# alpha @ hw as three fp32r products of high and low parts, both behind the transposes of unit 4

## The diff under test

alpha's exponentials and the scaled hw are each split into a high part, rounded to fp32r by ScalarE, and a low part, the rest, by VectorE. Each graph's product is then high x high + high x low + low x high, added up in the bank. ScalarE gets one more copy a pair; VectorE one subtraction for alpha and one operation a graph for hw, which reads the bank again. The product of the first graph moves from ahead of the transposes of unit 4 to behind them, so that both products now lie between the transposes of units 4 and 5. The prologue's transposed weights use xs as scratch in place of hw.

```diff
--- before.py
+++ after.py
@@ -79,10 +79,13 @@
         hT1_lo = sb("hT1_lo", [P, C, PAIR, P], F32R)
         tT = sb("tT", [P, C, PAIR, P])
         alphaT = sb("alphaT", [P, PAIR, P])
+        alphaT_hi = sb("alphaT_hi", [P, PAIR, P], F32R)
+        alphaT_lo = sb("alphaT_lo", [P, PAIR, P], F32R)
         alpha_nmax = sb("alpha_nmax", [P, PAIR])
         alpha_sum = sb("alpha_sum", [P, PAIR])
         alpha_rsum = sb("alpha_rsum", [P, PAIR])
-        hw = sb("hw", [P, PAIR, D])
+        hw_hi = sb("hw_hi", [P, PAIR, D], F32R)
+        hw_lo = sb("hw_lo", [P, PAIR, D], F32R)
         v = sb("v", [P, PAIR, D])
         qT = sb("qT", [P, 2, PAIR, P])
         kT = sb("kT", [P, 2, PAIR, P])
@@ -155,6 +158,9 @@
         alpha_ready = sem("alpha_ready")
         hw_done = sem("hw_done")
         hw_ready = sem("hw_ready")
+        hw_split = sem("hw_split")
+        alpha_hi_ready = sem("alpha_hi_ready")
+        alpha_split = sem("alpha_split")
         ao_done = sem("ao_done")
         x1_ready = sem("x1_ready")
         xn1_ready = sem("xn1_ready")
@@ -188,7 +194,7 @@
 
 
         wT = [[xn1[:, 0], xn1[:, 1], v[:, 0], v[:, 1]],
-              [hw[:, 0], hw[:, 1]] + [tT[:, 2 * k:2 * k + 2].rearrange("p c b n -> p (c b n)") for k in range(2)]]
+              [xs[:, 1, 0], xs[:, 1, 1]] + [tT[:, 2 * k:2 * k + 2].rearrange("p c b n -> p (c b n)") for k in range(2)]]
 
 
         stage = [probs[:].rearrange("p s h k -> p s (h k)"), probsT[:].rearrange("p s h k -> p s (h k)")]
@@ -321,11 +327,13 @@
                                                 bias=alpha_nmax[:, b:b + 1],
                                                 accum_out=alpha_sum[:, b:b + 1])
                 last.then_inc(alpha_exp, 1)
+                wait(act, alpha_exp, n, 1, 1)
+                nc.scalar.activation(alphaT_hi[:], alphaT[:], ACT.Copy).then_inc(alpha_hi_ready, 1)
 
             def scale_hw(n, b):
                 wait(act, alpha_ready, n, 1, 1)
                 wait(act, hw_done, n, 2, b + 1)
-                nc.scalar.activation(hw[:, b], hw_bank[b][:], ACT.Copy,
+                nc.scalar.activation(hw_hi[:, b], hw_bank[b][:], ACT.Copy,
                                      scale=alpha_rsum[:, b:b + 1]).then_inc(hw_ready, 1)
 
             def relu_h1(n):
@@ -501,6 +509,18 @@
                 wait(dve, alpha_exp, n, 1, 1)
                 nc.vector.reciprocal(alpha_rsum[:], alpha_sum[:]).then_inc(alpha_ready, 1)
 
+            def alpha_lo(n):
+                wait(dve, alpha_hi_ready, n, 1, 1)
+                nc.vector.tensor_tensor(alphaT_lo[:], alphaT[:], alphaT_hi[:].bitcast(F32),
+                                        ALU.subtract).then_inc(alpha_split, 1)
+
+            def lo_hw(n, b):
+                wait(dve, alpha_ready, n, 1, 1)
+                wait(dve, hw_ready, n, 2, b + 1)
+                nc.vector.scalar_tensor_tensor(hw_lo[:, b], hw_bank[b][:], alpha_rsum[:, b:b + 1],
+                                               hw_hi[:, b].bitcast(F32), ALU.mult,
+                                               ALU.subtract).then_inc(hw_split, 1)
+
             def residual0(n, parity, b):
                 wait(dve, ao_done, n, 2, b + 1)
 
@@ -575,6 +595,9 @@
             split_lo_weight(6)
             mask_alpha(0)
             alpha_sums(0)
+            alpha_lo(0)
+            lo_hw(0, 0)
+            lo_hw(0, 1)
             residual0(0, 0, 0)
             graph_stats(1, 0, xs[:, 0], 0)
             residual0(0, 0, 1)
@@ -607,8 +630,13 @@
                 mask_scores(g, parity, 4)
                 if more:
                     alpha_sums(n)
+                    alpha_lo(n)
                 mask_scores(g, parity, 5)
+                if more:
+                    lo_hw(n, 0)
                 normalise(g, 4)
+                if more:
+                    lo_hw(n, 1)
                 normalise(g, 5)
                 if more:
                     residual0(n, 1 - parity, 0)
@@ -713,8 +741,12 @@
 
             def alpha_hw(n, b):
 
-                wait(pe, hw_ready, n, 2, b + 1)
-                nc.tensor.matmul(hw_bank[b][:], alphaT[:, b], hw[:, b], start=True, stop=True).then_inc(ao_done, 1)
+                wait(pe, alpha_split, n, 1, 1)
+                wait(pe, hw_split, n, 2, b + 1)
+                nc.tensor.matmul(hw_bank[b][:], alphaT_hi[:, b], hw_hi[:, b], start=True, stop=False)
+                nc.tensor.matmul(hw_bank[b][:], alphaT_hi[:, b], hw_lo[:, b], start=False, stop=False)
+                nc.tensor.matmul(hw_bank[b][:], alphaT_lo[:, b], hw_hi[:, b], start=False,
+                                 stop=True).then_inc(ao_done, 1)
 
             def transpose_x1(n):
 
@@ -860,10 +892,9 @@
 
                     wait(pe, alpha_masked, n, 1, 1)
                 project_q(g, 3)
+                transpose_probs(g, 4)
                 if more:
                     alpha_hw(n, 0)
-                transpose_probs(g, 4)
-                if more:
                     alpha_hw(n, 1)
                 transpose_probs(g, 5)
                 project_k(g, 3)
```

## The computation

```python
def _L0_gnn_ref(feature, graph, weight, wq, wk):
    output = jnp.einsum('bni,io->bno', feature, weight)          # hw
    q = jnp.einsum('bni,io->bno', feature, wq)
    k = jnp.einsum('bni,io->bno', feature, wk)
    alpha = jnp.einsum('bno,bmo->bnm', q, k)
    alpha = jnp.maximum(alpha, 0.0) * (graph != 0).astype(alpha.dtype)
    alpha = jax.nn.softmax(alpha, axis=1)
    return jnp.einsum('bnm,bmo->bno', alpha, output)             # alpha @ hw
...
h = jnp.maximum(_layernorm(x, axis=-1), 0.0)
x = x + _L0_gnn_ref(h, adj, ...)
h = jnp.maximum(_layernorm(x, axis=-1), 0.0)
x = x + _L1_gnn_ref(h, adj, ...)      # attention with 16 heads and the mask adj
```

## Baseline

| what | value |
|---|---|
| median of three runs | 1687.48 us |
| the profiled execution | 1682.51 us, span 1680.7 us |
| busy share: TensorE, VectorE, ScalarE, GpSimd | 97%, 64%, 55%, 7% |
| TensorE idle, ended by the normalisation (VectorE L535) | 20.4 us in 40 waits; its weight loads 47.6 us in 74 |
| alpha @ hw (L717) | 64 products of 128x512, two matrix passes each |
| the pair at 895 to 914 us: transposes of units 4, 5, 6 start | 903.38, 904.68, 913.77 us |
| there: ScalarE's exponentials of unit 5 | 901.94 to 903.58 us |
| there: VectorE idle before the reciprocals of units 4 and 5 | 0.98 and 1.42 us |
| VectorE, 128x512 taken from a bank with a second operand (L508) | 0.68 us |

### Profiler output for the unedited kernel

How to read it: one execution, slowest core, us unless ns; L and a number is a source line. 1 busy time by engine, 2 the same in 40 slices (tenths; PEclk the granted TensorE clock), 3 DMA queues, 4 the chain that set the end, 5 groups by cost and what they waited for, 6 DMA issues and landing times.

```text
span 1680.7 us, 35404 instructions
## 1 busy us (share of the span) xinstructions
PE 1632.3 (97%) x13312; PEld 1354.0 (81%) x13312; DVE 1072.4 (64%) x2185; ACT 921.1 (55%) x3154; POOL 122.0 (7%) x103
## 2 busy tenths in 40 slices
PE   7899999999999999999999999999999999999996
PEld 4788888888888888888888888888888888888884
DVE  4566666666666766666766666766666766666753
ACT  4355655655655655655655655655655555655553
POOL 0000000000000000000000000000000000000000
PEclk9999999999999999999999999999999999999997
DMA  5000000000000000000000000000000000000000
GB/s 200 17 26 19 28 17 27 28 25 16 28 16 27 28 25 16 28 16 28 28 25 16 28 16 28 28 25 16 28 16 28 28 25 16 28 16 29 26 14 13
DMA packets 31565, 45.77 MB, mean 27 GB/s; under 512 B 3248, under 2 KB 11440, under 8 KB 31536
## 3 DMA queue, kind: packets, MB, share of 16 engines
q1 hardware_dynamic: 29808, 45.10, 7.8%
q10 hardware_dynamic: 1728, 0.27, 0.1%
HBM read 28.58 MB, written 16.78 MB: 27 GB/s over the span
## 4 chain that ended last, share of the span: by engine, by line
PE 74%; DVE 11%; ACT 10%; issue 3%; DMA 1%; DVEq 0%; POOL 0%; ACTq 0%
ACT probs L353 9%; PE head L765 7%; PE head L774 4%; PE p L655 4%; PE q L643 4%; PE head L756 4%; PE s L695 4%; PE p L657 4%; PE p L656 4%; PE q L645 4%; PE q L644 4%; DVE probs L535 3%; DVE nmax L527 3%; DVE probs L524 3%; PE q L655 2%
## 5 line engine op out<-in xcount | busy, mean ns | idle before, releaser
L353 ACT ACTIVATE probs<-probs,nmax 128x128 f32<-128x128 f32 x1024 | 397.0, 391 | 265.3 <-DVE nmax L527 265.3
L524 DVE SCALAR_TENSOR_TENSOR probs<-head,mask_add 128x512 f32<-128x512 f32 x256 | 174.8, 683 | 46.0 <-PE head L756 44.8
L541 DVE SCALAR_TENSOR_TENSOR attT_lo<-head,bv,attT_hi 128x256 fp32r<-128x256 f32 x128 | 61.8, 483 | 212.2 <-ACT attT_hi L364 212.1
L353 ACT ACTIVATION_READ_ACCUMULATOR probs<-probs,nmax 128x1 f32 x1024 | 193.6, 189 | 0.0
L765 PEld LDWEIGHTS head<-ident,probs 128*128 128x128 f32 x1024 | 116.0, 141 | 94.1 <-DVE probs L535 47.6
L765 PE MATMUL head<-ident,probs 128*128 128x128 f32 x1024 | 160.5, 280 | 23.6 <-DVE probs L535 20.4
L535 DVE TENSOR_TENSOR probs<-probs,rsums 128x512 f32<-128x512 f32 x256 | 177.2, 692 | 8.8
L527 DVE TENSOR_REDUCE nmax<-probs 128x4 f32<-128x512 f32 x256 | 175.7, 686 | 8.8
L359 ACT ACTIVATE probsT<-head 128x512 f32<-128x512 f32 x256 | 148.1, 593 | 39.7 <-PE head L765 39.4
L533 DVE RECIPROCAL rsums<-sums 128x4 f32<-128x4 f32 x256 | 45.6, 178 | 191.0 <-ACT probs L353 191.0
L260 POOL TENSOR_TENSOR rstd<-var_eps,minus_half 128x2 f32<-128x2 f32 x64 | 44.6, 696 | 1459.7 <-DVE var_eps L447 1459.7
(11 more groups left out here) (166 smaller groups left out, 4264.0 us busy)
## 6 DMA issues: line engine op xcount, KB each, us to landing
x_in_sb<-in_x SPq DMA_DIRECT2D x32, 512.0 KB, 3.4
out_x<-xs SPq DMA_DIRECT2D x32, 512.0 KB, 2.8
adj_sb<-in_adj SPq DMA_DIRECT2D x32, 128.0 KB, 2.1
probs<-in_L_gnn_wq SPq DMA_DIRECT2D x1, 1024.0 KB, 5.9
probsT<-in_L_gnn_wk SPq DMA_DIRECT2D x1, 1024.0 KB, 8.5
probs<-in_L_gnn_weight SPq DMA_DIRECT2D x1, 1024.0 KB, 5.5
probsT<-in_L_gnn_Wq SPq DMA_DIRECT2D x1, 1024.0 KB, 6.4
probs<-in_L_gnn_Wk SPq DMA_DIRECT2D x1, 1024.0 KB, 5.0
```

The costliest lines, as they stand in the source:

```text
L353: last = nc.scalar.activation(probs[:, s, j], probs[:, s, j], ACT.Exp, bias=nmax[:, s, j:j + 1], accum_out=sums[:, s, j:j + 1])
L524: nc.vector.scalar_tensor_tensor(probs[:, s], head_bank[:, :, b * P:(b + 1) * P], SCALE, mask_b, ALU.mult, ALU.add).then_inc(score_masked, 1)
```

## Timing with the edit

New time over old: 1.0133, so slower.

| | before | after |
|---|---|---|
| median of four runs | 1686.2 us | 1711.17 us |
| range | 1684.06 to 1695.24 | 1704.24 to 1713.08 |
| profiled execution, span | 1682.51, 1680.7 us | 1711.89, 1709.7 us |

The changed kernel is slower: ratio 1.0133, 95% interval 1.0093 to 1.0174. The spans are 29.0 us apart.

What follows compares the result with a forecast made beforehand. TensorE, 97% busy, sets the pace on average, but a ScalarE and VectorE chain bounds the changed stretch. Gain of 0 to 0.05 us a pair and prologue plus 1 us net to nothing: 1687 us, range 1679 to 1695.

Steps and rivals of the forecast that it cites:

- Net: nothing: Whole kernel: 0 to 0.05 us a pair gained, work added mostly in idle time, prologue plus 1 us, together no change.
- The work is worth 0 to 0.05 us a pair: Alpha products to unit 6's transposes: of TensorE's saving only 0 to 0.05 us a pair was expected as gain.
- TensorE saves about 0.2 us, of which the transposes of unit 5 leave 0.1: Both graphs' products save 0.30 us, less about 0.1 for switching; unit 5's transposes, awaiting its normalisation, leave 0.1 us.
- What is left is lost at the wait of unit 6: The remaining 0.1 us meets unit 6's wait, whose chain runs from unit 5's normalisation through residual, statistics and second norm.
- ScalarE's copy fits into its idle time: ScalarE's alphaT copy, about 0.47 us, fits its 0.51 us wait for the reciprocal; may push the scaling by 0.05 us.
- VectorE's additions fit into theirs: VectorE's added 0.4 + 2 x 0.68 us mostly fits the 0.98 and 1.42 us idle before units 4 and 5's reciprocals.
- The prologue costs 1 us more: In the prologue, the change was expected to add 1 us.
- The way to a slower kernel: hw's second low part, ahead of unit 5's normalisation, holds the chain 0.6 us a pair, 19 us, to 1706 us; slower 0.09.

## Afterwards

### Why the prediction was wrong: the work was worth next to nothing, as forecast, and the code no longer fitted

The forecast was 1687 us, nothing gained and nothing lost; the kernel took 1711.17 us (ratio 1.0133).

**The main cause is TensorE's instruction fetch.** TensorE runs a loop over two pairs, 1733 instructions before and 1745 after. Before, it was fetched once (20 packets of instructions in the whole run, 0.33 MB). The change puts 12 instructions ahead of the loop and 12 into it; with them each of the 13 jumps back brought nine packets of 16 KB (137 packets, 2.24 MB), and TensorE stood idle at the loop's head 13 times, 26.5 us in all, waiting for no engine. The proof is in both directions. With 220 padding instructions ahead of TensorE's first work (small products that nothing reads, which only move the loop against the blocks) the changed kernel took 1679.53 us, with 21 packets and no such wait. With 24 padding instructions and none of the change's work, the kernel before took 1711.82 us, with 137 packets and 28.6 us of that wait; with 12 it took 1679.18 us, in one run.

The picture that fits all seven traces: the memory holds eight blocks, of about 257 instructions by the distance of the fetches. The loop, 1733/257 = 6.7 blocks long, may touch seven, with one fetched ahead; where its end reaches into an eighth, the block fetched ahead throws out the one with the loop's head, and in a cyclic walk every block is then gone when its turn comes. That the fetches are nine an iteration, eight and one, agrees. The traces allow a count. Number TensorE's instructions in the order in which they ran, and let one block end anywhere between the 3011th and the 3022nd, and the others at steps of 257 before and behind it:

| kernel | the loop's first and last instruction | blocks touched | fetches an iteration |
|---|---|---|---|
| before | 1268 to 3000 | 7 | 0 |
| before, 12 padding instructions | 1279 to 3011 | 7 | 0 |
| before, 24 | 1291 to 3023 | 8 | 9 |
| before, 40 | 1307 to 3039 | 8 | 9 |
| changed | 1280 to 3024 | 8 | 9 |
| changed, 120 padding instructions | 1399 to 3143 | 8 | 9 |
| changed, 220 | 1499 to 3243 | 7 | 0 |

The place of the block's end is fitted to these runs, and the order in which blocks are thrown out is inferred from the fetches, not seen.

The Trainium skill (Runtime: NRT & Kernel Launch, Instruction fetch mechanics) says that TensorE's instruction memory holds 2048 instructions, is refilled in 16 KiB blocks of 256, and that a taken branch to a page which isn't there stalls until it is fetched. The traces agree in the block (16 KB, 257 instructions) and in the stall (2.0 us on average), and they fit the size: a loop of 1745 instructions ran without a fetch, and loops that touched eight blocks didn't. The same section speaks of a two-page window in which a branch target must lie; for TensorE the measurement decides otherwise, since a jump back over 1733 instructions cost nothing in the kernel before.

**The clock adds to it.** After TensorE had stood idle from 214.8 to 216.9 us, the granted clock was 0.54 on average over the next 3.5 us; in the clock record it fell to half speed, 1.2 GHz, after 7 of the 13 jumps. Iterations without such a fall took 102.4 us (one of them 102.9), with one 103.9 to 104.2 us, against 100.78 us in the changed kernel with 220 padding instructions. That is 1.6 us for the fetch and 1.6 us for the clock. The fetch costs less than its idle time of 2.0 us because some 0.4 us is won back later in the iteration: the transposes 8 us behind the scores alone come 0.32 us sooner after them than in the kernel with padding. 13 x 1.6 + 7 x 1.6 = 32 us, where the spans of the changed kernel without and with padding differ by 32.4 us. With padding the clock did not fall in the loop at all.

**The step that failed** is "Net: nothing", a sum that held the terms of work alone. It counted busy time, waits and order, and put at nothing, without a reason, that the engine at the limit also has to get its instructions. That term measured some 32 us of span with the clock's part in it; the changed kernel without it, 1679.53 us, lies in the range forecast. The range ended at 1695 us for the same reason.

Point by point, by the changed kernel with 220 padding instructions:

- *The work is worth 0 to 0.05 us a pair.* All but held: jump to jump it took 100.78 us against 100.90, that is 0.06 us a pair, some 2 us in 32 pairs. The whole kernel was 0.24% faster than the kernel before in the same runs (interval 0.02% to 0.45%), but that can't be put down to the change: the kernel before with 12 padding instructions took the same, 1679.18 us in its one run.
- *TensorE saves about 0.2 us, of which the transposes of unit 5 leave 0.1.* The 0.1 held, the 0.2 was 0.3. From the start of the stretch between the projections of q and k to those transposes it was 2.15 us before (902.53 to 904.68) and 2.04 us in the rows below (900.57 to 902.61), 0.11 less. The last product starts at 902.17 and the array is free 0.23 us later, at 902.40, which would have been 1.83 us, 0.32 less: the switch to fp32r cost its 0.1 us, but the transposes of unit 4 took 0.36 us in place of 0.44. The transposes of unit 5 start at 902.61, just after the normalisation's end at 901.86 + 0.69 = 902.55.
- *What is left is lost at the wait of unit 6.* For the most part it wasn't. The wait is there, with 0.36 us of idle time before and after. But from the start of unit 5's normalisation to the transposes of unit 6 it was 9.95 us before (903.82 to 913.77) and 9.88 us now (901.86 to 911.74), so 0.07 us of the 0.11 got through. That part of the chain was read as VectorE's alone. In the kernel before, unit 6's masks (909.60) came right after two things that ended together, VectorE's second norm at 908.57 + 1.00 = 909.57 and TensorE's scores at 908.81 + 0.73 = 909.54; now the scores end 0.07 us earlier against the normalisation and the masks start 0.06 us earlier.
- *ScalarE's copy fits into its idle time; VectorE's additions fit into theirs.* Held. From the maximum of alpha to unit 5's normalisation it was 6.64 us before (897.18 to 903.82) and 6.65 us now (895.21 to 901.86). VectorE's idle time before unit 5's reciprocal fell from 1.42 to 0.70 us, as the second low part of hw took its 0.75 us there.
- *The prologue costs 1 us more.* Open. TensorE's first jump back came at 214.72 us in the kernel before, at 212.21 us in the same kernel with 12 padding instructions, and at 213.05 and 213.53 us in the changed kernel without and with 220: it varies by more than the term.
- *The way to a slower kernel: that low part holds up unit 5.* It did not: it ended at 900.94, the exponentials of unit 5 at 901.62. The kernel was slower by a way that was not on the list.

The pair on TensorE, in the changed kernel with padding:

```profile
900.57 0.60 PE L797 MATMUL head<-ident,probs 128*128 128x128 f32 x4
900.93 0.48 PE L746 MATMUL q<-hw_hi,alphaT_hi 128*128 128x512 f32 x1
901.24 0.39 PE L747 MATMUL q<-hw_lo,alphaT_hi 128*128 128x512 f32 x1
...
902.17 0.40 PE L748 MATMUL p<-hw_hi,alphaT_lo 128*128 128x512 f32 x1
902.61 0.66 PE L797 MATMUL head<-ident,probs 128*128 128x128 f32 x4
...
906.78 0.73 PE L788 MATMUL head<-kT,qT 32*128 32x128 f32 x16
...
911.74 0.65 PE L797 MATMUL head<-ident,probs 128*128 128x128 f32 x4 [0.36 <-DVE probs L555]
```

And on VectorE:

```profile
895.21 0.42 DVE L505 TENSOR_REDUCE alpha_nmax<-alphaT 128x2 f32<-128x256 f32 x1
...
900.19 0.75 DVE L520 SCALAR_TENSOR_TENSOR hw_lo<-p,alpha_rsum,hw_hi 128x512 fp32r<-128x512 f32 x1
901.65 0.18 DVE L553 RECIPROCAL rsums<-sums 128x4 f32<-128x4 f32 x1 [0.70 <-ACT probs L361]
901.86 0.69 DVE L555 TENSOR_TENSOR probs<-probs,rsums 128x512 f32<-128x512 f32 x1
...
907.58 0.69 DVE L544 SCALAR_TENSOR_TENSOR probs<-head,mask_add 128x512 f32<-128x512 f32 x1
```

The rows of the kernel before that go with them, beside those shown ahead (VectorE, TensorE, VectorE):

```profile
897.18 0.42 DVE L497 TENSOR_REDUCE alpha_nmax<-alphaT 128x2 f32<-128x256 f32 x1
...
908.81 0.73 PE L756 MATMUL head<-kT,qT 32*128 32x128 f32 x16
...
909.60 0.69 DVE L524 SCALAR_TENSOR_TENSOR probs<-head,mask_add 128x512 f32<-128x512 f32 x1
```

### What to carry to other kernels

Where an engine at 97% runs a long loop, count its instructions from jump to jump as well as its microseconds, and look at the page's row of instruction packets: if it grows by the number of iterations times the blocks of the loop, the loop has fallen out of the instruction memory. A change that gains a little and adds a dozen instructions can then measure as a loss of over 1%, and any other change that moves the loop, a longer prologue too, can give or take as much. Before such a change is dropped, time it once with the loop moved by idle instructions ahead of it: here the changed kernel went from 1711.17 to 1679.53 us. Do the same to the kernel before, or the place of the code is taken for the worth of the change: with 12 such instructions it took 1679.18 us (one run), so in a good place the two kernels are equal to within what these runs can tell.

### What the runs showed of the hardware that had not been expected

- 24 instructions ahead of a loop cost 1.64%, 12 cost nothing (1711.82 us, and 1679.18 us in one run), and the loop itself was unchanged.
- With the same loop and the same fetches, its place still seems to set the price: 1711.17 us (103.3 us an iteration in the trace) for the changed kernel without padding, 1725.27 us in one run (104.1 us an iteration) with 120 padding instructions, where TensorE waited a second time 7 times (7.8 us) and the clock fell in every second iteration.
- In the changed kernel TensorE stood idle for 1.9 to 2.3 us at each jump, and the granted clock fell after 7 of the 13 (0.54 after the jump at 214.8 us, 1.00 after the next). The length of the idle time doesn't decide it: the clock fell after the shortest, 1.88 us, and not after the longest, 2.26 us. What does stays open. In the loops without these waits it never fell.
